# Two pieces of the last tile of x come by two DMAs each, cut at partition 120

## The chip, the cores and the metric

The kernel runs on one core of a Trainium2 chip. Its time is the device time of one execution in microseconds (us); of several runs the median counts. TensorE, VectorE, ScalarE and GpSimd work beside each other, each on its own queue of instructions; SyncE (SP) issues most of the DMAs. Every DMA is spread over the core's DMA engines, of which there are 16, and adds 16 to a semaphore when all of it has landed.

## The reference

x has the shape (T, B, C, N) = (4, 32, 384, 196): four time steps, 32 samples, 384 channels, 196 positions. It is normalised in 16 groups, goes through a spiking block, and is added to the result. Cut to what matters:

```
x = x + conv(gn(x))            # gn: mean and variance of each (t, b, group of 24 channels)
conv(x):
    h = batchnorm(x, fc2_gamma, fc2_beta)       # per channel, over t, b, n
    h = lif(h)                                  # over t: v += (x - v) / 1.5; s = v >= 1; v = 0 where s
    h = einsum('tbcn,hc->tbhn', h, fc1_w) + fc1_b      # 384 -> 1536 channels
    h = batchnorm(h, fc1_gamma, fc1_beta)
    h = lif(h)
    return einsum('tbhn,ch->tbcn', h, fc2_w) + fc2_b   # 1536 -> 384
```

Both batchnorms need statistics over all samples, so x is read once for the statistics before the first product can start, and the hidden tensor is written to DRAM and read again.

## The kernel before, in words

The 32 samples go in 16 pairs (G = 16), one pair a tile. A tile of x lies in SBUF as 128 partitions with 4 time steps (T), 2 samples, 3 channels (KC) and 196 positions in each; one time step of a pair is a *piece*, 588 KB. Channel 3p + k lies on partition p in chunk k. Four tiles fit (XRING = 4).

1. *Statistics of x.* For g = 0 to 15 SP waits until slot g % 4 is free (`x_free`, from the fourth tile on), then issues the four pieces of pair g in turn (`load_piece`, L344), with the first parts of fc1_w between them. Each piece has its own semaphore `x_loaded[r][t]` (r the slot, t the time step). The last piece (pair 15, t = 3) comes in three DMAs, one for each k (L340), with semaphores of their own. After it SP issues the two remaining parts of fc1_w (L349). VectorE waits for a piece and runs `bn_stats` (BATCH_NORM_STATS2, L768) over its three chunks, 192 of them in all. GpSimd works out the statistics of the first 12 tiles meanwhile. After the last bn_stats VectorE has a row of small dependent steps (L798 to L878) with two sums by TensorE (L1251) and two roots by ScalarE between, up to `affine1`, the scale and shift of the batchnorm. TensorE has nothing to compute here; matmuls without use (`stay_busy`, L1245) fill it from the end of tile 14 on.
2. *First product.* The order of pairs is turned (`pair_of`): the pairs 12 to 15 are in SBUF already and go first, as s = 0 to 3; the others are loaded again (`reload`). ScalarE normalises (L568) after a wait for the same `x_loaded`, VectorE makes the spikes (L906, L910, L920), TensorE multiplies (L1261, L1276, L1311), ScalarE copies the results (L620, L581) and SP stores them to `h_spill`.
3. *Second product* from L1333 on, with the residual of x added by DMAs, and the stores of the result.

What touches the change: `load_piece` issues; the waits for `x_loaded` are in VectorE's loop of bn_stats and in ScalarE's `normalise`. Pair 15 is loaded once only, into slot r = 3, as the fourth load of that slot; later loads of slot 3 are of other pairs.

Of the kernel before, what the change touches and what calls it, by code (L numbers as in the profile page):

```python
# [15 lines left out]
P = 128  # L16
PAIR = 2
G = B // PAIR
# [9 lines left out]
XRING = 4  # L28
# [40 lines left out]
def pair_of(s):  # L69

    return (s + G - XRING) % G
# [16 lines left out]

BUSY = (12, 2, 6, 8)
PIECES = T * FIRST  # L90

FIRST_CHUNKS = (1, 0, 2)
JOB = {sm: j for j, sm in enumerate(JOBS)}
# [8 lines left out]
def spiking_mlp(nc, x, fc1_w, fc1_b, fc1_gamma, fc1_beta, fc2_w, fc2_b, fc2_gamma, fc2_beta, out):  # L102
    with ExitStack() as ctx:
# [3 lines left out]
        def sem(name):  # L107
            return ctx.enter_context(nc.semaphore(name))
# [21 lines left out]
        x_ring = x_mem[:, :].rearrange("p (r t b k n) -> p r t b k n", r=XRING, t=T, b=PAIR, k=KC)  # L130
# [83 lines left out]
        x_loaded = [[sem(f"x_loaded{r}_{t}") for t in range(T)] for r in range(XRING)]  # L214
# [66 lines left out]
        pivot_away, y_sum, ahead_squares, past_pivot = (tiny[:, 9, i * KC:(i + 1) * KC] for i in range(4))  # L281
        magnitudes = [spikes2_mem[:, 12 * NS + C:12 * NS + 2 * C], lif2_state[:, :, :].rearrange("p c n -> p (c n)")[:, 0:H]]

        def w_part(n, i):
            if n == 0:
                rows = slice(i * W1_PART, (i + 1) * W1_PART)
                return w1_nat[:, rows, :], fc1_w.rearrange("(p m) c -> p m c", m=HC)[:, rows, :], rows
            return w2_nat[:, i:i + 1, :], fc2_w.rearrange("(p k) h -> p k h", k=KC)[:, i:i + 1, :], slice(i, i + 1)
# [10 lines left out]
        def dram(a, t, g):  # L299
            return a[t, g * PAIR:(g + 1) * PAIR, :, :].rearrange("b (p k) n -> p b (k n)", k=KC)  # L300
# [35 lines left out]
        def _(sp):  # L336
            def load_piece(g, r, t):
                if g == G - 1 and t == T - 1:
                    for k in range(KC):
                        sp.dma_start(x_ring[:, r, t, :, k, :],  # L340
                                     x[t, g * PAIR:(g + 1) * PAIR, :, :].rearrange("b (p k) n -> p b k n", k=KC)[:, :, k, :]
                                     ).then_inc(x_loaded[r][t] if k == KC - 1 else x_last[k], 16)
                    return
                sp.dma_start(x_ring[:, r, t, :, :, :].rearrange("p b k n -> p b (k n)"), dram(x, t, g)  # L344
                             ).then_inc(x_loaded[r][t], 16)

            def load_weight(n, i):
                here, there, _ = w_part(n, i)
                sp.dma_start(here, there).then_inc(w_loaded[n][i], 16)  # L349

            def load_tile(g, r):
                for t in range(T):
                    load_piece(g, r, t)

            for g in range(G):
                if g >= XRING:
                    sp.wait_ge(x_free, g - XRING + 1)
                for t in range(T):
                    load_piece(g, g % XRING, t)
                    if (g, t) in W_PARTS:  # L360
                        load_weight(0, W_PARTS[g, t])
# [87 lines left out]
            for i in range(END_JOBS):  # L449
                s, m = JOBS[LAST * HC + i]  # L450
# [53 lines left out]
        def _(act):  # L504
# [3 lines left out]
            def sum_magnitudes(n, i, first=0, last=None):  # L508

                here, _, rows = w_part(n, i)  # L510
                act.wait_ge(w_loaded[n][i], 16)
                for j, row in list(enumerate(range(rows.start, rows.stop)))[first:last]:
                    if n or row:
                        act.wait_ge(w_summed, n * HC + row)
                    act.activation(magnitudes[n], here[:, j, :], ACT.Abs,
                                   accum_out=tiny[:, n, row:row + 1]).then_inc(w_summed, 1)
# [46 lines left out]
            def normalise(s, e):  # L563
                t, k = e // KC, e % KC
                r, g = s % XRING, pair_of(s)
                act.wait_ge(affine1_ready, 1 if s == 0 else 2 if s < XRING else 3)
                act.wait_ge(x_loaded[r][t], 16 * (G // XRING + s // XRING))
                act.activation(x_ring[:, r, t, :, k, :], x_ring[:, r, t, :, k, :], ACT.Identity,  # L568
                               scale=affine1[:, g, e:e + 1], bias=affine1[:, g, T * KC + e:T * KC + e + 1]
                               ).then_inc(y_act, 1)  # L570
# [52 lines left out]
            for k in FIRST_CHUNKS[1:]:  # L623
                normalise(0, k)
            for e in range(KC, 3 * KC):
                normalise(0, e)
            keep_pieces(0)
            for e in range(3 * KC, T * KC):
                normalise(0, e)
# [45 lines left out]
            for i in range(END_JOBS):  # L675
                s, m = JOBS[LAST * HC + i]
# [52 lines left out]
        def _(dve):  # L729
            count = [0]  # L730

            def link(ins):
                count[0] += 1
                ins.then_inc(dve_step, 1)
                dve.wait_ge(dve_step, count[0])
# [10 lines left out]
            def weight_scales(n, sc, first, last):  # L746
                dve.wait_ge(w_summed, n * HC + last)
                big = tiny[:, n, first:last]
                link(dve.tensor_scalar(big, big, 2.0 ** -100, None, ALU.max))
                expo = tiny[:, 2 + n, first:last].bitcast(I32)  # L750
                link(dve.tensor_scalar(expo, big.bitcast(I32), 0x7F800000, None, ALU.bitwise_and))
                link(dve.tensor_scalar(sc[:, 0, first:last].bitcast(I32), expo, -1.0, float(268 << 23), ALU.mult, ALU.add))
                link(dve.tensor_scalar(sc[:, 1, first:last].bitcast(I32), expo, float(-(14 << 23)), None, ALU.add))
                dve.sem_inc(w_scales, 1)

            for g in range(G):
                r = g % XRING
                for t in range(T):
                    by_part = g == G - 1 and t == T - 1
                    if not by_part:  # L760
                        dve.wait_ge(x_loaded[r][t], 16 * (g // XRING + 1))
                    for k in range(KC):
                        if by_part and k < KC - 1:
                            dve.wait_ge(x_last[k], 16)
                        elif by_part:
                            dve.wait_ge(x_loaded[r][t], 16 * (g // XRING + 1))
                        e = (g * T + t) * KC + k
                        ins = dve.bn_stats(stats[:, 6 * e:6 * e + 6], x_ring[:, r, t, :, k, :])  # L768
                    if t == T - 1:
                        ins.then_inc(x_free, 1)  # L770
                    if t == T - 1:
                        if g == AHEAD + 1:
                            dve.wait_ge(ahead_root, 2)
                            dve.reciprocal(gn_rstd[:, 0:AT], gn_rstd[:, 0:AT]).then_inc(ahead_inverse, 1)
                        if g == W_SCALED:
                            weight_scales(0, scale1, 0, EARLY_ROWS)
                            dve.wait_ge(par2_loaded, 48)
                            link(dve.tensor_scalar(beta1, par2[:, 2, :], 1.0 / TAU, None, ALU.mult))
                            link(dve.tensor_scalar(gain16, par2[:, 1, :], math.sqrt(4.0 * GROUPS) / TAU, None, ALU.mult))
# [81 lines left out]
            g = pair_of(0)  # L861
# [82 lines left out]
            g, r = pair_of(0), 0  # L944
# [136 lines left out]
            for i in range(END_JOBS):  # L1081
                s, m = JOBS[LAST * HC + i]
# [54 lines left out]
            k, n = KC - 1, G - 1  # L1137
# [78 lines left out]
        def _(pe):  # L1216
# [40 lines left out]
            for c, k in enumerate(FIRST_CHUNKS):  # L1257
                pe.wait_ge(first_chunks, c + 1)
                for m in range(FIRST):
# [3 lines left out]
                    if c == KC - 1:  # L1263
                        ins.then_inc(first_done, 1)
            for i in range(FIRST, PIECES):
                t, m = i // FIRST, i % FIRST
# [25 lines left out]
            for j, (s, m) in enumerate(JOBS):  # L1292
# [6 lines left out]
                if j < FIRST + 2:  # L1299
                    pe.wait_ge(first_read, PIECES - T * (FIRST + 1 - j))  # L1300
                else:
# [88 lines left out]
```

## Time and profile before

| | us |
|---|---|
| median of 3 runs | 1648.01 (1647.53 to 1648.13) |
| the profiled execution | 1647.3 |
| its span, first to last instruction | 1645.5 |
| outside the span | 1.8 |
| PE busy | 1542.3 (94%) |
| VectorE busy | 1372.7 (83%) |
| ScalarE busy | 837.2 (51%) |

Durations and points in time below come from the profiled execution and count from the start of its span. PE is TensorE, DVE is VectorE, ACT is ScalarE, POOL is GpSimd; a q behind the name means the engine's sequencer, which waits and issues. L768 is line 768 of the kernel. A chain of work is followed back from the last instruction: at each step to what released it, or to the instruction before it on its engine.

### The profile page before, as it was taken

The page shows a single profiled execution, that of the slowest core. Times are in us where ns is not written, and L with a number is a line of the kernel's source. Part 1 is how long each engine was busy: PE and PEld are TensorE (multiplying, and loading weights), DVE is VectorE, ACT ScalarE, POOL GpSimd, SP SyncE. Part 2 cuts the span into 40 slices and gives each one's busy share as a digit, 9 for nine tenths or more (in the row PEclk, how much of TensorE's full clock was granted, in tenths as well). Part 3 has the DMA queues.
Part 4 walks back from the last instruction along what each step waited for, and adds up shares of the span by engine and source line. Part 5 has one row for each costly group of instructions (what it writes and reads, how often), then busy time and mean ns, then how long its engine had stood idle before and what let it go on. Part 6 is the DMA issues. An engine that isn't in the chain of part 4 may idle for free.

```text
span 1645.5 us, 19227 instructions
## 1 busy us (share of the span) xinstructions
PE 1542.3 (94%) x7334; PEld 720.3 (44%) x7334; DVE 1372.7 (83%) x1923; ACT 837.2 (51%) x778; POOL 139.5 (8%) x114
## 2 busy tenths in 40 slices
PE   0149999999999999999999999999999999999999
PEld 0025444444444444444445544444444444444455
DVE  7999776767677777896998999989989989889951
ACT  1238566665555555553645654455455644454530
POOL 0120000000000000000000111011211110111220
PEclk9669999999999999999999999999999999999999
DMA  9968967778666666547997699999999999999974
GB/s 366 395 235 264 345 260 271 273 277 289 255 240 238 248 269 253 209 201 262 326 331 231 226 342 336 337 285 289 289 316 306 319 336 328 318 292 288 286 207 101
DMA packets 179117, 462.33 MB, mean 281 GB/s; under 512 B 58321, under 2 KB 72401, under 8 KB 179025
## 3 DMA queue, kind: packets, MB, share of 16 engines
q1 hardware_dynamic: 149056, 423.30, 68.6%
q0 software_dynamic: 20128, 35.44, 12.8%
q10 hardware_dynamic: 9840, 2.36, 0.9%
q8 instruction: 57, 0.93, 0.2%
q14 instruction: 36, 0.29, 0.1%
HBM read 264.85 MB, written 192.68 MB: 278 GB/s over the span
## 4 chain that ended last, share of the span: by engine, by line
PE 91%; DMA 3%; SPq 2%; DVE 2%; ACT 1%; issue 0%; ACTq 0%; DVEq 0%
PE psum L1311 44%; PE psum L1333 40%; PE psum L1338 6%; DMA x_mem<-in_x 3%; SPq L344 2%; DVE spikes_mem L768 1%; PE psum L1287 1%; PE psum L1349 1%; ACT x_mem L568 0%; DMA h_spill<-mem 0%; SPq L349 0%; PE psum L1276 0%; ACT mem L620 0%; ACT mem L581 0%; ACT spikes_mem L636 0%
## 5 line engine op out<-in xcount | busy, mean ns | idle before, releaser
L1311 PE MATMUL psum<-mem 128*128 128x512 fp8e4 (+1 forms) x3432 | 733.7, 376 | 1.2 <-ACT mem L581 1.2
L1311 PEld LDWEIGHTS psum<-mem 128*128 128x128 f16 x3432 | 335.3, 98 | 397.0 <-ACT mem L581 2.5
L935 DVE BATCH_NORM_STATS2 mem<-mem 128x6 f32<-128x512 f32 x540 | 337.6, 681 | 148.3 <-ACT mem L581 147.8
L581 ACT ACTIVATE mem<-psum 128x1536 f32<-128x1536 f32 (+1 forms) x188 | 272.7, 1451 | 316.7 <-PE psum L1311 311.0
L594 ACT ACTIVATE x_mem<-x_mem,affine 128x1568 f32<-128x1568 f32 x192 | 310.2, 1686 | 75.9 <-DMA x_mem<-h_spill 70.1
L1041 DVE SCALAR_TENSOR_TENSOR lif_state<-x_mem 128x784 f32<-128x784 f32 x288 | 269.3, 968 | 47.3 <-ACT x_mem L594 46.9
L1044 DVE SCALAR_TENSOR_TENSOR x_mem<-lif_state,x_mem 128x784 f32<-128x784 f32 x288 | 267.7, 968 | 0.6
L1333 PE MATMUL psum<-spikes_mem,w_lo 128*128 128x512 fp8e4 x756 | 204.3, 379 | 0.0
L1333 PE MATMUL psum<-mem,w_hi 128*128 128x512 fp8e4 x756 | 204.3, 379 | 0.0
L1333 PE MATMUL psum<-mem,w_lo 128*128 128x512 fp8e4 x756 | 204.3, 379 | 0.0
L1333 PE MATMUL psum<-spikes_mem,w_hi 128*128 128x512 fp8e4 x756 | 204.3, 379 | 0.0
L703 ACT ACTIVATE mem<-psum,par,scale 128x1372 f32<-128x1372 f32 x42 | 62.5, 1487 | 236.3 <-PE psum L1333 236.3
L1210 POOL DMA_DIRECT2D mem<-in_x x29 | 51.2, 1998 | 1115.2 <-ACT mem L698 565.2
L568 ACT ACTIVATE x_mem<-x_mem,affine 128x392 f32<-128x392 f32 x191 | 130.8, 704 | 12.9 <-issue 12.0
L1333 PEld LDWEIGHTS psum<-spikes_mem,w_lo 128*128 128x128 f16 x756 | 74.0, 98 | 89.2
L1333 PEld LDWEIGHTS psum<-spikes_mem,w_hi 128*128 128x128 f16 x756 | 74.0, 98 | 89.2
L1333 PEld LDWEIGHTS psum<-mem,w_lo 128*128 128x128 f16 x756 | 74.0, 98 | 89.2
L1333 PEld LDWEIGHTS psum<-mem,w_hi 128*128 128x128 f16 x756 | 74.0, 98 | 89.1
L768 DVE BATCH_NORM_STATS2 spikes_mem<-x_mem 128x6 f32<-128x392 f32 x192 | 95.0, 557 | 11.4 <-DMA x_mem<-in_x 10.4
L1056 DVE TENSOR_SCALAR spikes_mem<-x_mem 128x3136 fp8e4<-128x3136 f32 x48 | 84.5, 1796 | 0.4
L1056 DVE TENSOR_SCALAR mem<-x_mem 128x3136 fp8e4<-128x3136 f32 x48 | 84.2, 1796 | 0.0
L1212 POOL DMA_DIRECT2D mem<-in_x x45 | 70.8, 2602 | 0.0
(173 smaller groups left out, 700.6 us busy)
## 6 DMA issues: line engine op xcount, KB each, us to landing
x_mem<-h_spill SPq DMA_DIRECT2D x96, 1568.0 KB, 11.9
h_spill<-mem SPq DMA_DIRECT2D x180, 768.0 KB, 4.2
x_mem<-in_x SPq DMA_DIRECT2D x111, 588.0 KB, 11.5
mem<-in_x POOLq DMA_DIRECT2D x46, 588.0 KB, 11.4
out<-mem SPq DMA_DIRECT2D x46, 588.0 KB, 6.2
h_spill<-mem SPq DMA_DIRECT2D x8, 784.0 KB, 9.7
mem<-in_x POOLq DMA_DIRECT2D x14, 294.0 KB, 6.0
out<-mem SPq DMA_DIRECT2D x14, 294.0 KB, 4.7
```

What stands on the lines that cost most here:

```text
L568: act.activation(x_ring[:, r, t, :, k, :], x_ring[:, r, t, :, k, :], ACT.Identity, scale=affine1[:, g, e:e + 1], bias=affine1[:, g, T * KC ...
L581: act.activation(there, here, ACT.Copy).then_inc(g1_read, 1)
L594: act.activation(hid[:, u % UNITS, i, :], hid[:, u % UNITS, i, :], ACT.Identity, scale=affine2[:, 0, m:m + 1], bias=affine2[:, 1, m:m + 1] ...
L768: ins = dve.bn_stats(stats[:, 6 * e:6 * e + 6], x_ring[:, r, t, :, k, :])
L935: ins = dve.bn_stats(h_stats[:, m, T + (s - 1) * BLOCKS + i, :], stage[:, j % STAGES, i * BANK:(i + 1) * BANK])
L1041: ins = dve.scalar_tensor_tensor(out=state, in0=here, scalar=1.0, in1=here, op0=ALU.is_lt, op1=ALU.mult)
L1044: ins = dve.scalar_tensor_tensor(out=after, in0=state, scalar=KEEP, in1=after, op0=ALU.mult, op1=ALU.add)
L1056: dve.tensor_scalar(spikes2[n % 2][:, 2 * q:2 * q + 2, :], hid[:, u % UNITS, :, :], 1.0, None, ALU.is_ge, saturate=False).then_inc(spikes2 ...
L1212: pool.dma_start(resid[:, n % RESIDS, t * PAIR:(t + 1) * PAIR, :, :].rearrange("p b k n -> p b (k n)"), dram(x, t, pair_of(n)), accum_op=A ...
L1311: ins = pe.matmul(here[:, i, :], w[:, m, k, :], spikes1[:, s % SPIKE_RING, k, i * size:(i + 1) * size], start=(n == 0), stop=(n == 2 * KC ...
L1333: ins = pe.matmul(banks[e % 2][:, i, :], w[:, m, k * P:(k + 1) * P], spikes2[n % 2][:, m, i * BANK:(i + 1) * BANK], start=(m == 0 and w is ...
L1338: ins = pe.matmul(by_sample[:, e % 2, t * PAIR:(t + 1) * PAIR, :], w[:, m, k * P:(k + 1) * P], spikes2[n % 2][:, m, t * PN:(t + 1) * PN], ...
```

## The change

Pair 15's pieces of t = 1 and t = 2 are issued as two DMAs each, partitions 0 to 119 and then 120 to 127. Both add 16 to the same semaphore, so all later waits for `x_loaded[3][1]` and `x_loaded[3][2]` ask for 16 more; `loaded(r, t, n)` gives the value after n loads. The piece of t = 0, the three parts of t = 3, and all other tiles stay as they are.

```diff
+SPLIT_STEPS = (1, 2)
+SPLIT_AT = 120
...
+        def loaded(r, t, n):
+
+            return 16 * (n + (n >= G // XRING and r == XRING - 1 and t in SPLIT_STEPS))
...
-                sp.dma_start(x_ring[:, r, t, :, :, :].rearrange("p b k n -> p b (k n)"), dram(x, t, g)
-                             ).then_inc(x_loaded[r][t], 16)
+                split = g == G - 1 and t in SPLIT_STEPS
+                for at in (slice(0, SPLIT_AT), slice(SPLIT_AT, P)) if split else (slice(0, P),):
+                    sp.dma_start(x_ring[at, r, t, :, :, :].rearrange("p b k n -> p b (k n)"), dram(x, t, g)[at, :, :]
+                                 ).then_inc(x_loaded[r][t], 16)
...
-                act.wait_ge(x_loaded[r][t], 16 * (G // XRING + s // XRING))
+                act.wait_ge(x_loaded[r][t], loaded(r, t, G // XRING + s // XRING))
...
-                        dve.wait_ge(x_loaded[r][t], 16 * (g // XRING + 1))
+                        dve.wait_ge(x_loaded[r][t], loaded(r, t, g // XRING + 1))
...
-                            dve.wait_ge(x_loaded[r][t], 16 * (g // XRING + 1))
+                            dve.wait_ge(x_loaded[r][t], loaded(r, t, g // XRING + 1))
```

## Rows read from the trace of the kernel before

**Rows 1.** The page: span, engines, 40 slices, the chain by engine.

```profile
span 1645.5 us, 19227 instructions
PE 1542.3 (94%) x7334; PEld 720.3 (44%) x7334; DVE 1372.7 (83%) x1923; ACT 837.2 (51%) x778; POOL 139.5 (8%) x114
...
PE   0149999999999999999999999999999999999999
...
DMA  9968967778666666547997699999999999999974
...
PE 91%; DMA 3%; SPq 2%; DVE 2%; ACT 1%; issue 0%; ACTq 0%; DVEq 0%
```

**Rows 2.** The chain of waits, 87 to 116: start, us, what.

```profile
89.81 13.62 DMA x_mem<-in_x
103.45 1.50 DVE spikes_mem L768 x3
104.97 2.92 DVE spikes_mem L768 x6
107.91 0.24 DVE spikes_mem L798
...
114.86 0.18 DVE affine L878
```

**Rows 3.** The timeline of PE, 100 to 142: start, us, what.

```profile
116.06 4.15 PE L1261 MATMUL psum<-mem 128*128 128x392 fp8e4 x24 [1.00 <-DVE mem L954]
```

**Rows 4.** The chain of waits, 130 to 1645.

```profile
141.91 614.76 PE psum L1311 x2880
```

**Rows 5.** L768 by stretch: length, busy (count), clock, DMA share, GB/s.

```profile
101.91:103.45 1.54, 1.51 (x5) 0.50 1.08 349
103.45:104.97 1.52, 1.50 (x3) 0.50 1.10 398
104.97:106.39 1.42, 1.42 (x3) 0.85 1.03 410
...
41.20:46.93 5.73, 5.73 (x13) 1.00 1.04 394
```

**Rows 6.** Landings: L340, then L344 at 60 to 65 and 0.5 to 2.

```profile
L340 SPq DMA_DIRECT2D x_mem<-in_x x3: 1374/2022/3317, 91.7 to 97.2; - x3
...
DMA to landing us min/median/max: 9.6/11.1/13.8
...
DMA to landing us min/median/max: 12.3/12.4/12.5
...
DMA to landing us min/median/max: 4.1/5.6/7.0
```

**Rows 7.** DMA packets in 107.75 to 109.45.

```profile
DMA packets 8, 0.03 MB, mean 19 GB/s; under 512 B 1, under 2 KB 1, under 8 KB 8
...
q1 hardware_dynamic: 8, 0.03, 4.7%
```

**Rows 8.** DMA queues in 33.7 to 35.4, then in 95.4 to 97.

```profile
q14 instruction: 1, 0.01, 1.2%
...
q14 instruction: 1, 0.01, 1.3%
```

**Rows 9.** The timeline of all engines, 80 to 150.

```profile
97.30 10.58 DVE L768 BATCH_NORM_STATS2 spikes_mem<-x_mem 128x6 f32<-128x392 f32 x21 [0.82 <-DMA x_mem<-in_x]
```

**Rows 10.** The timeline of SP, 96 to 135.

```profile
98.57 2.17 SPq L349 DMA_DIRECT2D mem<-in_L_conv_fc_w  x2
130.48 0.81 SPq L381 DMA_DIRECT2D h_spill<-mem  x2
```

**Rows 11.** All engines by stretch, the granted PE clock third from the end.

```profile
105.40:108.80 3.40, 1.37 (x8) 0.62 (x7) 3.33 (x12) 0.00 (x0) 0.00 (x0) 1.00 0.43 170
108.82:112.20 3.38, 3.16 (x10) 1.16 (x8) 2.15 (x13) 1.60 (x6) 0.00 (x0) 0.50 0.01 4
112.30:120.00 7.70, 6.25 (x34) 2.97 (x32) 7.00 (x27) 5.95 (x14) 0.00 (x0) 1.00 0.01 2
```

## Prediction

> **What bounds the kernel now.** Read the page first. TensorE is busy for 94% of the span, and the chain that ended last is 91% PE; transfers of x_mem<-in_x hold 3% of it [rows 1]. The 40 slices say where: in the first two and a half slices (41 us each) PE is nearly idle while the DMA row stands at 9. That is the pass over x for the statistics, and the only part of the program that the diff touches. The chain in order of time then shows how this pass ends: an issue by SP at 89.81, 13.62 us until it lands, three BATCH_NORM_STATS2 from 103.45, six more from 104.97, and from 107.91 the long row of small VectorE steps up to the first affine at 114.86 + 0.18 [rows 2]. Nothing there waits for anything but the step before. The first real matmuls follow at 116.06, and from 141.91 PE runs in one piece of 614.76 us [rows 3, 4]. So whatever the last tile gains or loses passes one to one to the end; the question is only what ends last between 101.9 and 107.9.
>
> Who is it? [rows 5] cut VectorE's twelve BATCH_NORM_STATS2 of the last tile into its four pieces (t = 0 to 3). Three of them take 1.42 when they wait for nothing (t = 2, 104.97 to 106.39), and 5.73 for twelve back to back earlier, that is 1.43 for three (the counts in brackets include one that a stretch's edge cuts). The pieces t = 0 and t = 1 take 1.54 and 1.52: VectorE waits about 0.11 us for piece 1 and 0.09 us for piece 2. From 104.97 it waits no more: the first part of piece 3 lands at 91.7 + 13.8 = 105.5 and the last at 97.2 + 9.6 = 106.8 [rows 6], and VectorE comes to them at 106.39 and, two operations later, at 107.3. The pass is thus bound by DMA and VectorE at nearly the same pace.
>
> **What makes a piece late.** A piece has landed when the last of the 16 DMA engines has. In 107.75 to 109.45, the tail of the last weight piece, eight packets are left, at 4.7% of 16 engines, less than one engine [rows 7]: one engine runs up to 1.7 us behind the other fifteen. It fell behind where an 8 KB instruction packet came in among the x packets (33.7 to 35.4, and 95.4 to 97.0); VectorE's wait of 0.82 at 97.30 is the second of these, and issue to landing grew from 12.4 to 13.6 [rows 2, 6, 8, 9]. The late engine sets the landings at the end, since a piece counts only when its share is in too.
>
> **The change, part by part.**
> (1) Piece 1 and piece 2 of pair 15 lose partitions 120 to 127 from their main transfer. Before, each of 16 engines carries 8 partitions of a piece in the 1.52 us from piece to piece [rows 5]. If the 120 run on 15 engines, 8 partitions each, those need the same 1.52, and one engine is left out of two pieces: 3.0 us of work less. If that one is the late one, its lag of 1.7 is gone before piece 3. Bounds: nothing (another engine is left out) to 1.7 us earlier landings.
> (2) The 8 partitions come in a transfer of their own. Spread over eight engines it is one partition each, 1.52/8 = 0.19 us per piece, 0.38 for both; on one engine it would be 1.52 per piece. I take 0.19, since every 588 KB piece of the trace runs at all engines' pace, and keep the other end for the range.
> With (1) and (2) piece 1 lands at 103.43 - 1.7 + 0.2 = 101.9, piece 2 at 104.95 - 1.7 + 0.4 = 103.6 (it is taken up at 104.97 now), and the last part of piece 3 about 106.8 - 1.7 + 0.4 = 105.5.
> (3) What is late next: VectorE. Piece 0 is not split, and is taken up at 101.91 as before. From there twelve operations need 4 x 1.43 = 5.72, and the present 107.91 - 101.91 = 6.00 holds 0.11 + 0.09 of waiting; the rest is the step to the next line. So the chain is 0.20 us shorter, though the DMA may end 1.3 us earlier. This is the term that decides.
> (4) SP issues two transfers more. An issue of a part of piece 3 takes 1.4 to 3.3 us there [rows 6], because the queue is full; after its last issue at 98.57 (2.17 for two) SP has nothing until 130.48 [rows 10]. If the two small transfers take a whole place each in that queue, those behind them are issued up to 2 x 1.5 = 3.0 us later. The last part of x is issued 9.6 us before it lands [rows 6], and with an empty queue the first piece needed 4.1 [rows 6]: 5.5 us of cover. Cost 0; without that cover it would be 3.0 us.
> (5) The waits of ScalarE and VectorE on these two semaphores ask for 16 more. They are constants; no instruction is added, and nothing is queued behind a new wait. The later ScalarE reads of these tiles come after 116 us. Cost 0.
> (6) TensorE's clock. The granted clock is 1.00 (2.4 GHz) from 105.4 to 108.8, 0.50 (1.2 GHz) to 112.2, and 1.00 again after it [rows 11]. The rise at 112.2 is 3.9 us ahead of the first real matmuls, whose start moves by 0.2: no change. If a slow stretch of 3.4 us fell on the matmuls instead, half of it, 1.7 us, would be lost.
>
> Sum: -0.20 + 0 + 0 + 0 = -0.2 us. The profiled execution took 1647.3 (its span 1645.5 and 1.8 around it), so it would take 1647.1; it lies 0.7 under the median, so against the median of 1648.0 I forecast 1647.8. A measurement of this kernel can tell about 0.2%, 3.3 us, from no change.
>
> **Rule against row.** On which engine is left out, the trace is silent. The Trainium skill ("DMA: Bandwidth & Descriptors", "Why a DMA increments its semaphore by 16 and not by 1") says that a transfer runs on the largest count up to 16 that divides its rows, lowest engines first: 15 engines for 120, eight for 8, engine 15 without work. The same page, "Latency and other measured facts", calls engines 7 and 15 usually slower. By these the answer is -0.2 if the late one is 15, and +0.4 if it is 7.
> Against the change speaks a rule of the same page, "Rules for kernel authors": two transfers to disjoint groups of partitions share the engines, so one transfer should be used. By it the sum would be 0; [rows 7] show one engine late, which that rule doesn't consider.
>
> **Rivals.**
> A, no relief: the engine left out is not the late one. The late engine then carries one partition more of both pieces: piece 2 lands 0.38 later, VectorE starts it at 105.35, and six operations later all is 0.38 late. 1648.4. For it: nothing in the rows names the late engine. [...]
> B, slower: the 120-partition transfers run at half pace, 3.04 instead of 1.52, because their engines meet in their targets or only eight take part; or each small one runs on one engine, 1.52 more. The fifteen engines are up to 1.7 ahead of the late one, so they end piece 0 at 100.2, piece 1 at 103.4 and piece 2 at 106.7 (3.04 + 0.19 each); VectorE ends at 106.7 + 2.9 = 109.6, 1.7 late. If the late engine takes part it is 101.9 + 6.5 + 2.9 = 111.3, 3.4 late. 1649.7 to 1651.4. Piece 2 is taken up at 104.97 now, so it decides from the point where both pieces take over 104.97 - 100.2 = 4.8, that is 2.2 for a main transfer beside 0.19 for the small one. For it: a shape that no transfer of the trace has. The Trainium skill ("SBUF — State Buffer", "Door 1: The DMA port swizzle") has partitions 32 apart on one port, so engines with eight neighbouring partitions each would meet in pairs; no row shows that.
> C, one engine: the 120 partitions run on a single one, 120 x 0.19 = 22.8 us per piece. 1648 + 45 = 1693.
> D, more gain: without the profiler VectorE waits more for the late engine than 0.2. Then up to the 1.7 of the lag: 1646.3. Against: both paces are in [rows 5], and twelve operations in 5.73 leave no room.
> E, it doesn't do what it says: the small transfer also reaches the late engine, and all stays. 1648.0.
>
> **How the numbers follow.** Forecast 0.47, A 0.23, B 0.17, C 0.02, D 0.05, E 0.06. The range runs from D, 1646.3, to 1650.0, B's near end and half of the spread of the three runs (0.3); B's far end, C and surprises of the clock are left out, about 0.15. Over 0.2% slower needs 1651.3: C and the far end of B, 0.04. Over 0.2% faster needs 1644.7, beyond the whole lag: 0.01. Same: 0.95.
>
> **What would show it.** Right: no wait of VectorE before pieces 1 and 2 (three operations in 1.43), the small steps from about 107.7 instead of 107.91, x landing over 1 us sooner, and the tail of one engine at 107.75 gone. A: the tail stays and pieces 1 and 2 start 0.2 and 0.4 later. B: a wait of over 1 us before piece 2, at a DMA share well under 1. Wrong altogether: a difference after 116 us that is not a shift.

## The result, and the profile after

The changed kernel takes 1653.16 us (1652.61 to 1653.86, 7 runs), the kernel before 1647.53 (1646.45 to 1648.13, 7 runs): a ratio of 1.0035, 95% interval 1.0025 to 1.0044. That is 5.6 us slower, where 0.2 us less had been forecast, and above the upper end of the range, 1650.0. Of the rivals it is B, the slower one, and more than its price.

| | before, us | after, us |
|---|---|---|
| VectorE takes up piece 0 of the last tile | 101.91 | 104.79 |
| piece 1 | 103.45 | 107.72 |
| piece 2 | 104.97 | 110.27 |
| first affine set | 115.04 | 120.55 |
| first real matmul | 116.06 | 121.58 |
| PE begins its unbroken stretch | 141.91 | 147.78 |
| span | 1645.5 | 1651.4 |

The chain of waits of the changed kernel (start, us, what), against [rows 2]:

```profile
93.87 16.38 DMA x_mem<-in_x
110.27 2.92 DVE spikes_mem L777 x6
113.22 0.24 DVE spikes_mem L807
120.37 0.18 DVE affine L887
```

The chain ends in the same steps, but its last transfer takes 16.38 us from issue, at 93.87, to landing: the small one of piece 2, which queues behind all that was issued before it. VectorE's last six operations take 2.92 as before. The same operations by stretch (length, busy, clock, DMA share, GB/s), against [rows 5]:

```profile
104.79:107.72 2.93, 1.50 (x3) 0.50 1.08 236
107.72:110.27 2.55, 1.50 (x3) 0.85 0.96 360
110.27:111.70 1.43, 1.43 (x4) 1.00 0.28 107
```

VectorE works 1.50 of 2.93 and waits for the rest. The DMA share is 1.08 (it adds up the packets' times, and these overlap a little), so the DMA engines are not idle either: they are busy all the time and move 236 GB/s. Two lines of DMA packets in 100 to 102 us, first of before, then of after:

```profile
DMA packets 374, 0.79 MB, mean 397 GB/s; under 512 B 21, under 2 KB 44, under 8 KB 374
q1 hardware_dynamic: 374, 0.79, 103.3%
```

```profile
DMA packets 211, 0.42 MB, mean 211 GB/s; under 512 B 12, under 2 KB 41, under 8 KB 211
q1 hardware_dynamic: 211, 0.42, 101.5%
```

Divide the GB/s by the busy engines (16 times the share): a busy engine moves 397 / 16.5 = 24.0 GB/s before and 211 / 16.2 = 13.0 after. At these rates a packet of 2352 B (one sample's share of a partition) takes 98 ns before and 181 ns after. This quotient is the number by which the experiments are read; called the pace of an engine below.

The trace also keeps the time of each of the sixteen increments of a piece's semaphore, one for each engine that carries a share. The late engine is the last of them every time (the time of the last of the other engines, then that of the late one):

| | before, us | after, us |
|---|---|---|
| last piece of tile 14 | 98.53, 100.39 | 98.40, 101.79 |
| piece 0 of the last tile, whole | 100.04, 101.89 | 100.89, 104.77 |
| piece 1 | 101.55, 103.43 | 104.10, 107.70 |
| piece 2 | 103.11, 104.95 | 107.11, 110.25 |

Before, the late engine has its share of a piece in every 1.50 to 1.57. After, the same four shares, with its rows of the small DMAs, take it 2.76, 2.98, 2.93 and 2.55. Added up, that is 5.1 more than before, and with the 0.2 by which this execution was behind already it is the whole loss of 5.3. Of the 5.1 it loses 2.7 on two pieces that nobody had cut, and 2.4 on the cut ones. The other engines have piece 2 in 4.0 later than before, so the lag of the late one grows from 1.84 to 3.14. Each cut piece shows 23 increments instead of 16, from fifteen engines for the main DMA and eight for the small one; the two that come last, 107.43 and 107.70 for piece 1, are both read as the late engine's. The sixteenth engine is seen too: it had its share of piece 3's first part in at 101.22, when the others had theirs at 106.12 and later.

From there on nothing is made good, and little is added. From 110.27 to the first affine set it is 10.28 instead of 10.07. PE's unbroken stretch has the same 614.76 as in [rows 4]:

```profile
147.78 614.76 PE psum L1320 x2880
```

It starts 5.87 late, against 5.52 at the first real matmul. These last 0.35 are not of the change: PE's last pause before it, between its starts at 138.08 and 147.78, has 9.70 instead of 9.35, and a kernel without the cut, whose time is that of before, has the 9.70 too (the timeline of PE, experiment 1):

```profile
132.54 8.17 PE L1320 MATMUL psum<-mem 128*128 128x392 fp8e4 x48
142.24 8.01 PE L1320 MATMUL psum<-mem 128*128 128x392 fp8e4 x47 [1.53 <-ACT mem L590]
```

So 5.3 + 0.2 + 0.35 = about 5.9 us make up the difference of the spans, and 5.3 of it is there when piece 2 has landed.

### The profile page after: what moved, and what is told of

Same layout as the page of the kernel before. It is cut to its first block, busy times and chain, and to the rows that moved or that the text cites. A ratio compares the mean times of both kernels' runs of the same rounds, so it can differ in the third digit from the quotient of the medians.

```text
span 1651.4 us, 19229 instructions
## 1 busy us (share of the span) xinstructions
PE 1543.6 (93%) x7334; PEld 720.7 (44%) x7334; DVE 1371.5 (83%) x1923; ACT 837.2 (51%) x778; POOL 142.8 (9%) x114
## 4 chain that ended last, share of the span: by engine, by line
PE 92%; DMA 3%; SPq 2%; DVE 2%; ACT 0%; issue 0%; ACTq 0%; DVEq 0%
PE psum L1320 44%; PE psum L1342 40%; PE psum L1347 6%; DMA x_mem<-in_x 3%; SPq L353 2%; DVE spikes_mem L777 1%; PE psum L1296 1%; PE psum L1358 1%; PE psum L1285 1%; SPq L358 0%; ACT x_mem L577 0%; ACT mem L590 0%; PE psum L1260 0%; DVE x_mem L919 0%; DVE mem L968 0%
## 5 line engine op out<-in xcount | busy, mean ns | idle before, releaser
L1219 POOL DMA_DIRECT2D mem<-in_x x29 | 54.8, 2055 | 1112.1 <-ACT mem L707 565.1
L777 DVE BATCH_NORM_STATS2 spikes_mem<-x_mem 128x6 f32<-128x392 f32 x192 | 95.0, 556 | 16.7 <-DMA x_mem<-in_x 15.8
L919 DVE SCALAR_TENSOR_TENSOR x_mem<-mem,x_mem 128x588 f32<-128x588 f32 x96 | 69.9, 767 | 0.7 <-DVE scale L762 0.6
```

What stands on the lines that cost most here:

```text
L919: ins = dve.scalar_tensor_tensor(out=after, in0=state, scalar=KEEP, in1=after, op0=ALU.mult, op1=ALU.add)
```

## The experiments

After the result the theories were these. **M, meeting:** in a DMA of fewer than 128 partitions each engine has neighbouring partitions, two engines write to the same group of partitions at a time, and they halve each other's pace. **S, second:** a second DMA for a piece costs by itself, in issue or landing. **U, uneven:** 15 engines with a remainder on a few are a worse share than 16. **L, late:** most of it is the late engine, which has to carry more. All runs below are compared with runs of the kernel before on the same chip.

| | us | ratio, 95% interval | pace, 100 to 102 us |
|---|---|---|---|
| 1: cut between the samples | 1647.99 | 1.0002 (0.9992 to 1.0011) | 24.0 |
| 2: 120 partitions, rest not loaded | 1652.41 | 1.0027 (1.0017 to 1.0037) | 13.0 |
| 3: whole pieces, small DMAs beside | 1648.66 | 1.0007 (0.9998 to 1.0017) | 23.0 |
| 4: cut at 64 | 1652.92 | 1.0032 (1.0020 to 1.0043) | 12.5 |
| 5: cut at 112 | 1652.45 | 1.0029 (1.0018 to 1.0039) | 13.5 |
| 6: one piece cut at 120 | 1651.78 | 1.0023 (1.0013 to 1.0032) | |
| 7: cut in tile 8 | 1652.52 | 1.0029 (1.0018 to 1.0040) | |
| 8: less data, whole DMAs | 1647.22 | 0.9997 (0.9988 to 1.0007) | |
| 9: SBUF partitions 12 apart | 1649.62 | 1.0013 (1.0001 to 1.0024) | |
| 10: DRAM rows 12 apart | 1650.96 | 1.0019 (1.0008 to 1.0030) | |
| 11: whole pieces, 4 and 2 partitions beside | 1648.08 | 1.0005 (0.9993 to 1.0016) | |
| 12: cut in tile 1 | 1651.54 | 1.0026 (1.0015 to 1.0036) | |

**Experiment 1: two DMAs of 128 partitions.**

```diff
-                for at in (slice(0, SPLIT_AT), slice(SPLIT_AT, P)) if split else (slice(0, P),):
-                    sp.dma_start(x_ring[at, r, t, :, :, :]..., dram(x, t, g)[at, :, :]
+                for b in (slice(0, 1), slice(1, PAIR)) if split else (slice(0, PAIR),):
+                    sp.dma_start(x_ring[:, r, t, b, :, :]..., dram(x, t, g)[:, b, :]
```

> The same two pieces in two DMAs each, but cut between the two samples, so that each DMA still has 128 partitions. Theory M (meeting): a DMA of fewer than 128 partitions gives each DMA engine neighbouring partitions, two engines write the same target at a time, and each packet takes 170 ns instead of 95 (in the changed kernel, 99 to 105 us). Here nobody meets: packets at 95 ns, 1647.5, within 1 us of before. Theory S (the second DMA of a piece costs by itself, in issue or landing): as the changed kernel, 5 to 6 us over before. Theory U (15 engines and a remainder are an uneven load): 1647.5.

1647.99, and a ratio of 1.0002. As many DMAs as in the changed kernel, on the same semaphores, and no cost that could be resolved:

```profile
DMA packets 396, 0.80 MB, mean 398 GB/s; under 512 B 41, under 2 KB 66, under 8 KB 396
q1 hardware_dynamic: 396, 0.80, 103.8%
```

398 / 16.6 = 24.0 GB/s an engine. S falls.

**Experiment 2: the main DMA alone.**

```diff
-            return 16 * (n + (n >= G // XRING and r == XRING - 1 and t in SPLIT_STEPS))
+            return 16 * n
...
-                for at in (slice(0, SPLIT_AT), slice(SPLIT_AT, P)) if split else (slice(0, P),):
+                for at in (slice(0, SPLIT_AT),) if split else (slice(0, P),):
```

> The main DMA of 120 partitions alone; the last 8 partitions of both pieces are not loaded and keep the data of an earlier tile. M: most of the cost stays. The changed kernel takes up piece 2 at 110.27 instead of 104.97; without the two small ones 0.4 to 1.4 us less, so 3.9 to 4.9 over before, 1651.5 to 1652.5. S: 1647.5. U: 15 engines with their old share of 8 partitions are no slower: 1647.5 or 0.2 less.

1652.41, 4.8 over before. VectorE took up piece 2 at 109.36, 4.4 late and 0.9 ahead of the changed kernel. So most of the cost is of the DMA that carries less than before, and the two small ones add the rest.

```profile
109.36 2.92 DVE spikes_mem L777 x6
```

```profile
DMA packets 220, 0.44 MB, mean 221 GB/s; under 512 B 13, under 2 KB 42, under 8 KB 220
q1 hardware_dynamic: 220, 0.44, 105.9%
```

221 / 16.9 = 13.0 GB/s an engine, with the small transfers gone.

**Experiment 3: small DMAs beside whole pieces.** The kernel before, with a DMA of 7 rows behind piece 1 and one of 8 rows behind piece 2, into memory that is free then. Each has a semaphore of its own, and GpSimd marks when it is full.

```diff
+                if g == G - 1 and t in (1, 2):
+                    rows = 7 if t == 1 else 8
+                    sp.dma_start(lif1_state[32 * (t - 1):32 * (t - 1) + rows, :]..., dram(x, t, g)[P - rows:P, :, :]
+                                 ).then_inc(beside[t - 1], 16)
...
+                pool.wait_ge(beside[i], 16)
+                pool.memset(lif1_state[32 * i:32 * i + 7 + i, 0:4], 0.0).then_inc(beside_seen, 1)
```

> The pieces stay whole; beside piece 1 a DMA of 7 partitions and beside piece 2 one of 8 go into memory that is free at that time. GpSimd, idle then, marks the landing of each by a MEMSET. M: they are short, 0 to 1.5 over before. S: 3 to 5 over before. For the late engine: if it is among the first seven, both land late, with their pieces (103.6 and 105.3). If it is the eighth, the 7-partition DMA lands with the other engines (about 101.9) and the 8-partition one late (105.3). If it is neither, 101.9 and 103.6, and leaving out the last engine would have been leaving out the late one.

1648.66, 1.0 over before, at the edge of what was resolved. The timeline of GpSimd:

```profile
104.30 0.09 POOL L1215 MEMSET mem<- 7x4 f32 x1 [2.51 <-DMA mem<-in_x]
106.06 0.09 POOL L1215 MEMSET mem<- 8x4 f32 x1 [1.67 <-DMA mem<-in_x]
```

VectorE took up piece 1 at 103.75 and piece 2 at 105.56 here; the small ones landed 0.5 behind them. Both were held up by the late engine, the one with 7 rows too: of its seven increments six came from 100.90 to 101.80, and the last at 104.19. So an engine is late that works on every small DMA of at least 7 rows. In the changed kernel this engine carried its share of the main DMAs and a row of the small ones. Experiment 2 shows it in the main DMA alone, whose fifteenth increments came at 106.98 and 109.34, over 3 behind the fourteenth. What the prediction hoped to leave out was another engine.

**Experiment 4: an even load, cut at 64.** `SPLIT_AT = 64`, nothing else.

> The cut at partition 64 instead of 120: two DMAs of 64 partitions, 4 for each of 16 engines, so the load is even. M: engines 32 partitions apart meet in both halves, packets at 170 ns, 3.5 to 6 over before, 1651 to 1653.5. U: even, so 1647.5. S: as the changed kernel, 5.6 over.

1652.92, 5.3 over before, at a pace of 205 / 16.4 = 12.5:

```profile
DMA packets 197, 0.41 MB, mean 205 GB/s; under 512 B 23, under 2 KB 23, under 8 KB 197
q1 hardware_dynamic: 197, 0.41, 102.2%
```

64 rows can be shared by 16 engines evenly, and it costs about as much as 120 and 8. U falls; together with experiment 1, the number of partitions of a DMA is what counts.

**Experiment 5: cut at 112.** `SPLIT_AT = 112`.

> The cut at 112: 7 neighbouring partitions for each of 16 engines, then one each. M: the shares of 7 are out of step with groups of 4 and 32, so fewer engines meet at a time than at 120 or 64 (there packets took 170 ns): packets between 95 and 170, 2 to 4.5 over before. U, now as a theory of 15 engines only: 0.

1652.45, 4.7 over before, at 226 / 16.7 = 13.5 GB/s an engine:

```profile
DMA packets 221, 0.45 MB, mean 226 GB/s; under 512 B 29, under 2 KB 29, under 8 KB 221
q1 hardware_dynamic: 221, 0.45, 104.5%
```

I had expected 2 to 4.5, and packets of 95 to 170 ns; both lie just above it (2352 B at 13.5 are 174 ns). Seven neighbouring partitions for an engine are little better than eight. The profiled execution was one of the faster ones (1651.67); in it VectorE took up piece 2 at 108.33, 3.4 late.

**Experiment 6: one piece cut.** `SPLIT_STEPS = (2,)`.

> Only the piece of t = 2 is cut at 120. M: each cut piece costs by itself, so half of the 5.3 to 5.6: 2.2 to 3.2 over before, 1649.8 to 1650.8. If there is a fixed price for having any cut, the full 5.3 or nearly.

1651.78, 4.1 over before; 2.2 to 3.2 was expected. One piece costs more than half. The stretches between VectorE's pieces show why:

```profile
102.36:105.29 2.93, 1.51 (x4) 1.00 1.08 200
105.29:108.06 2.77, 1.51 (x4) 1.00 1.05 351
```

The piece that VectorE takes up at 105.29 is whole, and it comes 2.93 after the one before it instead of 1.54. The increments tell whose time it is: fifteen engines had this whole piece in by 102.52 and were on the cut piece behind it, and the late engine had its share in at 105.27, 2.93 after its share of the piece before. So the late engine loses its pace on a piece that nobody cut, while the others write a cut one that it has not reached.

**Experiment 7: the same cut in tile 8.** In the first pass over x only, `split = first and g == 8 and t in SPLIT_STEPS`.

> The same cut at 120 of t = 1 and t = 2, but in tile 8 of the first pass. M: the pass is paced by the DMAs to its end, so the loss is not made good: 3 to 5.5 over before. If later transfers catch up (VectorE has 0.1 us to spare per piece), or the cost hangs on the small weight parts and the end of the pass, under 1.

1652.52, 4.8 over before. VectorE reached the last tile at 106.51 instead of 101.91:

```profile
106.51:108.04 1.53, 1.51 (x3) 1.00 1.10 391
```

It took up piece 2 of tile 8 at 66.12 instead of 61.28, so of 4.8 us 4.6 were still lost 40 us later. The pass has hardly any slack to make them good, as the prediction's first part had it.

**Experiment 8: the DMAs relieved.** The kernel before; the pieces of t = 1 and t = 2 of the last tile bring one sample only.

```diff
-                sp.dma_start(x_ring[:, r, t, :, :, :]..., dram(x, t, g)
+                some = slice(0, 1) if g == G - 1 and t in (1, 2) else slice(0, PAIR)
+                sp.dma_start(x_ring[:, r, t, some, :, :]..., dram(x, t, g)[:, some, :]
```

> Whole DMAs as before, but the pieces of t = 1 and t = 2 of the last tile bring one of the two samples only; the other keeps older data, and the statistics are of that. So the DMAs end about 1.5 us sooner on all engines, the late one too. Step 3 of the prediction (VectorE is next, 0.20 us later): 0.2 under before, the twelve operations from 101.9 without a wait. If VectorE had more to give (rival D): 1 to 1.7 under before.

1647.22 against 1647.71, and the interval includes no change. The chain of waits:

```profile
102.02 5.73 DVE spikes_mem L769 x12
```

Twelve operations without a wait in 5.73, from 102.02 on. Step (3) of the prediction holds: with the DMAs about 1.4 us earlier at piece 2 (last increment at 103.53 instead of 104.95), VectorE gives back 0.2 us. For rival D nothing speaks: the medians differ by 0.5, not 1.7, though the interval reaches down to 2.0 less.

**Experiments 9 and 10: source or target.** The piece of t = 1 alone, in twelve DMAs of 11 or 10 rows. In experiment 9 the rows are neighbours in DRAM and 12 partitions apart in SBUF, in experiment 10 the other way round. Each puts the piece's rows on other partitions than they belong to.

```diff
+WIDE = [slice(i, P, 12) for i in range(12)]
+NEAR = [slice(11 * i, 11 * i + 11) if i < 8 else slice(8 + 10 * i, 18 + 10 * i) for i in range(12)]
...
-                for at in (slice(0, SPLIT_AT), slice(SPLIT_AT, P)) if split else (slice(0, P),):
-                    sp.dma_start(x_ring[at, r, t, :, :, :]..., dram(x, t, g)[at, :, :]
+                for here, there in zip(WIDE, NEAR) if g == G - 1 and t == 1 else ((whole, whole),):
+                    sp.dma_start(x_ring[here, r, t, :, :, :]..., dram(x, t, g)[there, :, :]
```

Experiment 10 has `x_ring[there, ...]` and `[here, :, :]`.

> The piece of t = 1 alone, as twelve DMAs of 11 or 10 rows each. In DRAM the rows of one DMA are neighbours; in SBUF they go to partitions 12 apart, so no two engines of a DMA write within the same group (the data lands on other partitions than it should). If the engines meet at the target, SBUF: packets near 95 ns in this piece. If they meet at the source, DRAM: 170 ns and more. The time is 1 to 3 over before in the first case, for 11 engines at most work on the piece and SP has eleven issues more.

> The same twelve DMAs with the sides changed over: rows 12 apart in DRAM, neighbouring partitions in SBUF (again other partitions than it should be). If the engines meet at the target: 11 engines in three or four groups, packets of 200 ns and more, and 1 to 4 us longer than the kernel with the wide partitions. If they meet at the source: 95 ns, and no longer than it.

1649.62 and 1650.96: with neighbouring partitions in SBUF it is 1.3 us longer than with neighbouring rows in DRAM, for the same DMAs, and 2.2 us in the profiled spans (1647.3 and 1649.6). The packets of 102 to 103.5 us, first of experiment 9, then of 10:

```profile
DMA packets 230, 0.45 MB, mean 300 GB/s; under 512 B 15, under 2 KB 51, under 8 KB 230
q1 hardware_dynamic: 230, 0.45, 86.3%
```

```profile
DMA packets 220, 0.28 MB, mean 190 GB/s; under 512 B 39, under 2 KB 133, under 8 KB 219
q1 hardware_dynamic: 219, 0.28, 107.4%
```

300 / 13.8 = 21.7 GB/s an engine with SBUF partitions apart, 190 / 17.2 = 11.1 with neighbours; in 99.9 to 102.5 it was 18.4 and 12.3. Why the first of each pair is below 24 stays open. The kernels also differ in how soon SP gets through its issues, and in experiment 9 the engines were idle for about a fifth of the time (shares of 0.76 and 0.86), so the difference of the times is not of the pace alone. The late engine shows the same on its two whole pieces in front: 2.16 and 1.49 in experiment 9, 3.23 and 2.57 in experiment 10. So rows side by side in DRAM don't make engines slow, and rows side by side in SBUF go with the slow pace. This speaks for a meeting of the writes into SBUF. But the two kernels change both sides at once, and a kernel with rows apart on both was not run: that reads 12 rows apart in DRAM are slow by themselves is not ruled out.

**Experiment 11: which engine is late.** As experiment 3, with 4 and 2 rows.

> Whole pieces, with a DMA of 4 partitions beside piece 1 and one of 2 beside piece 2, marked by GpSimd's MEMSETs. Their number of rows bounds the number of engines. In the kernel with 7 and 8 both landed with the late engine. If the late engine is among the first two: both late here too (104.0 and 105.3 or after). If it is third or fourth: late at 104 and early, near 103.3, at the second (its MEMSET follows the first). If it is fifth to seventh: 101.9 or so and 103.5. Time within 1 of before.

The timeline of GpSimd, and VectorE's stretches up to the pieces 1 and 2:

```profile
104.00 0.24 POOL L1215 MEMSET mem<- 4x4 f32 x2 [2.27 <-DMA mem<-in_x]
```

```profile
101.82:103.46 1.64, 1.50 (x3) 0.50 1.08 354
103.46:105.20 1.74, 1.51 (x4) 0.50 1.10 399
```

The DMA of 4 rows behind piece 1 landed at 104.0, later than piece 1 at 103.46: held up. The DMA of 2 rows behind piece 2 had landed when GpSimd came to it right afterwards, 1.1 us ahead of piece 2 at 105.20: not held up. The increments say the same: 101.18, 101.66, 101.83 and then 103.88 for the 4 rows, 103.41 and 103.64 for the 2. So an engine that serves 4 rows but not 2 is the late one. If the engines are given out in order, it is the third or fourth.

**Experiment 12: the cut where no engine is late.** As experiment 7, in tile 1.

> The cut at 120 of t = 1 and t = 2 in tile 1 of the first pass, which lands by about 18 us, before any engine has fallen behind (the first instruction packet among the x packets comes at 33.9). The cost is then the slower pace of the main DMAs and the small ones alone: two pieces at 2.9 to 3.2 instead of 1.52, 2.8 to 3.4 over before at the end of the pass, 1650.5 to 1651.2. In tile 8, with one engine 1.2 behind, VectorE reached the last tile 4.6 late and the kernel was 4.8 over before; in the last tile 5.3 and 5.6. If the late engine has no part in the cost, it is 4.6 or more here too.

1651.54, 4.0 over before; VectorE reached the last tile at 105.51, 3.6 late. The stretches between its pieces in tile 1, up to the two cut ones:

```profile
12.70:15.90 3.20, 1.51 (x4) 1.00 1.04 215
15.90:18.88 2.98, 1.50 (x4) 1.00 1.02 229
```

Two cut pieces take 3.20 + 2.98 where two whole ones take 3.04: 3.1 us more. The whole piece in front of them came 0.9 late as well (12.70 instead of 11.84), so that VectorE took up piece 2 at 18.88 instead of 14.86, 4.0 late; 3.6 of it was left at the last tile. That piece in front is what my 2.8 to 3.4 lacked, and the time is 0.3 above the 1651.2.

To compare the three places, each run's own start has to be taken off, for ahead of the cut pieces VectorE was 0.1 early in this run, 0.3 late in experiment 7 and 0.2 late in the changed kernel. The two cut pieces with what stands in front of them then cost 4.1 in tile 1, 4.6 in tile 8 and 5.1 in the last tile. The lag of the late engine behind the next one is 0.1, 0.9 and 1.8 at these places before; it grows from 0.1 to 0.9 at the instruction packet of 33.9 and from 0.9 to 1.8 at that of 95.5 [rows 8]. So four fifths of the loss come without any lag, from the slower pace alone, and the rest, 0.5 and 1.0, goes with the lag. That the lag is its cause is a reading of these three runs and of experiment 6. Of L's reason, that the late engine has to carry more, the increments show 0.27 and 0.20 for its rows of the small DMAs.

## Why the prediction was wrong

**What bounds the kernel:** right. A loss in the first pass goes through to the end of the kernel almost whole, wherever in the pass it arises: 4.6 of 4.8 in tile 8, 3.6 of 4.0 in tile 1 (experiments 7 and 12).

**What makes a piece late:** right that one engine lags, and that it fell behind at the two instruction packets; the increments show it (1.84 behind the next engine at piece 2), and experiments 3 and 11 show it in the small DMAs too.

**Step (1)** failed, and with it the forecast. "If the 120 run on 15 engines, 8 partitions each, those need the same 1.52" was carried over from the whole pieces [rows 5], all of which have 128 partitions. The count of partitions for an engine is the same 8; the pace of an engine is not, 13.0 GB/s instead of 24.0. The term that was put at 0, or at a gain, is 2.98 and 3.20 for a piece instead of 1.52 (experiment 12). In the changed kernel the late engine took 2.55 to 2.98 for each of four shares instead of 1.50 to 1.57, two of them of whole pieces: 5.1 us. The second half of the step failed too: one engine was left out, but it was not the late one (experiments 2 and 3), so there was no relief at all. By experiment 11 rival A's premise holds, though its 0.4 was lost in the rest.

**Step (2)**, the small DMAs at 0.19 each: 0.38 was put down for both. The late engine's own increments give 0.27 + 0.20 = 0.47, near it. Without them VectorE takes up piece 2 0.9 sooner (experiment 2), or 0.6 when each run's own start is taken off.

**Step (3)** held (experiment 8): VectorE would have limited the gain to about 0.2 us.

**Steps (4) and (5)** held: experiment 1 has as many DMAs on the same semaphores, and its cost is not resolved from none (1.0002). SP's last part of x was issued by 99.6, in time:

```profile
95.35 4.21 SPq L347 DMA_DIRECT2D x_mem<-in_x  x3
99.59 4.24 SPq L358 DMA_DIRECT2D mem<-in_L_conv_fc_w  x2
```

**Step (6)** held in its outcome. The slow stretch after the one fast one is longer now, 6.8 us instead of 3.4, with PE idle until 113.78 for want of statistics, but it ends before the first real matmuls at 121.58 (all engines by stretch, the granted clock third from the end):

```profile
108.50:111.90 3.40, 0.18 (x1) 0.00 (x0) 2.35 (x6) 0.00 (x0) 0.00 (x0) 1.00 0.61 233
111.90:118.70 6.80, 4.65 (x13) 1.74 (x14) 5.24 (x27) 2.01 (x7) 0.00 (x0) 0.50 0.02 9
118.75:126.00 7.25, 5.99 (x32) 2.90 (x32) 6.61 (x24) 6.13 (x13) 0.00 (x0) 1.00 0.01 2
```

**The rivals.** B was the right one: "the 120-partition transfers run at half pace, 3.04 instead of 1.52, because their engines meet in their targets". It had 0.17. Its pace was right (2.98 and 3.20 in experiment 12), its price, 1.7 to 3.4, was not. It took the fast engines to be 1.7 ahead and to keep that lead as a cushion. But while they wrote the cut pieces, the late engine lost its pace as well, on the whole pieces that it was still on, and VectorE got even piece 0, which nobody had cut, 2.88 late. The bound for a late engine that takes part (3.4) started from piece 0 at 101.9; with the 2.88 added it is above the 5.3 measured. The sign given for B came by half: VectorE waited 1.05 before piece 2, but at a DMA share of 1.08 and 0.96, not well under 1. What spoke for B was in the prediction, the rule of the Trainium skill's "SBUF — State Buffer" ("Door 1: The DMA port swizzle"), that partitions 32 apart share a port. No row spoke against it. Against this stood nothing but the pace of transfers of another shape, and that was given 0.47.

The paces fit this rule. Engines with eight neighbours each would meet in pairs, and two of them at 13.0 make 26.0 GB/s for a port, by estimate; a sixteenth of the fabric's 435 GB/s, which "DMA: Bandwidth & Descriptors" of the Trainium skill gives ("Bandwidth"), is 27.2. That engines slow each other down while cut pieces are under way is shown, for the late engine lost its pace on pieces of the old shape; that they meet in SBUF is likely from experiments 9 and 10, with DRAM reads far apart as the rival that was not tried; that it is at the ports of that rule rests on this fit alone.

The warning of the Trainium skill's "DMA: Bandwidth & Descriptors" ("Rules for kernel authors") against two transfers to disjoint halves of the partitions, which I had weighed at a cost of 0, pointed the right way. Its reason is that they share the engines, though, and the runs give another: two transfers of all 128 partitions cost nothing that could be resolved (experiment 1), two of 64 cost 5.3 us (experiment 4).

## What to carry to other kernels

A DMA's duration is that of its shape, and a row for one shape is no price for another. If a load from HBM to SBUF has to be cut while all DMA engines are busy, cut it along the free dimension and keep all 128 partitions; a cut by partitions nearly doubled the time of the bytes that it touched, whether even or not, and slowed whole pieces in front of them. Where all DMA engines are busy and the GB/s fall, divide one by the other: the pace of a busy engine tells contention from idleness in two lines of the profile.

## What the runs showed of the hardware that I had not expected

- A busy engine moves 24.0 GB/s while the transfers under way have 128 partitions and 12.5 to 13.5 while they have 120, 112 or 64 (experiments 1, 2, 4 and 5), at a DMA share of 1.0 or a little over in both.
- A cut piece slows pieces ahead of it in the queue: in experiment 6 a whole piece took 2.93 instead of 1.54, because one of the 16 engines was still on it and ran at about half its pace while the others wrote the cut one.
- An engine left out of two pieces does not wait for the others: it had its share of the next transfer in 4.9 us ahead of the next engine (101.22 and 106.12).
- The lagging engine was among those that serve 4 rows and not among those that serve 2 (experiment 11). The Trainium skill's "DMA: Bandwidth & Descriptors" ("Latency and other measured facts") calls engines 7 and 15 usually slower, with DMAs issued by GpSimd as its best guess at the cause; here SP issued them. If a DMA of few rows runs on the lowest engines, as the same page says ("Why a DMA increments its semaphore by 16 and not by 1"), this one was neither.
